# A GpSimd subtraction moved behind the FFN operand, and two reorderings around layer norms

**Profiler page.** The page is one execution under the profiler, slowest core; times in us unless marked ns, Lnnn a source line. Parts: engine busy times, 40 slices in busy tenths (PEclk is TensorE's granted clock), DMA queues, the critical chain, the costliest instruction groups (busy, mean ns, idle before and its releaser), DMA issues.

```text
span 251.1 us, 4195 instructions; the slowest of 8 cores (244.9 to 251.1 us)
## 1 busy us (share of the span) xinstructions
PE 226.8 (90%) x1599; PEld 160.8 (64%) x1600; DVE 151.2 (60%) x245; ACT 120.5 (48%) x193; POOL 73.6 (29%) x84
## 2 busy tenths in 40 slices
PE   5896999979399999999999999999993899999990
PEld 1464888657287775556555555545751899999980
DVE  7583697655049577768777777832379156424434
ACT  6746651032102216787685755688643564511211
POOL 8499866430000000204511610211127513500001
PEclk9997999999769999999999999999998699999997
DMA  6998035868978926092750500214089700000002
GB/s 166 216 343 285 3 61 145 241 184 170 201 277 169 167 55 243 4 229 76 201 125 4 127 4 0 61 69 129 3 281 296 303 0 0 3 0 0 4 0 84
DMA packets 13732, 30.92 MB, mean 123 GB/s; under 512 B 2380, under 2 KB 5708, under 8 KB 13584
## 3 DMA queue, kind: packets, MB, share of 16 engines
q1 hardware_dynamic: 13712, 30.65, 45.9%
HBM read 24.42 MB, written 5.77 MB: 120 GB/s over the span
## 4 chain that ended last, share of the span: by engine, by line
PE 66%; DMA 11%; SPq 7%; DVE 5%; POOL 4%; ACT 3%; issue 1%; DVEq 0%; ACTq 0%
PE ps_gu L1153 13%; PE ps_m L997 10%; PE ps_s L1028 10%; PE ps_y L1057 10%; PE ps_t L941 6%; PE ps_d L1162 6%; SPq L325 4%; DMA k_op<-k_parts 4%; DMA k_parts<-part_l 3%; DMA wqk_raw<-in_wqk 3%; PE ps_m L1110 2%; POOL wqk_l L458 2%; PE ps_m L1000 2%; DVE yq L877 1%; PE ps_qk L931 1%
## 5 line engine op out<-in xcount | busy, mean ns | idle before, releaser
L635 ACT ACTIVATE prob<-ps_s 128x512 f32<-128x512 f32 x96 | 52.0, 597 | 22.5 <-PE ps_s L1028 21.5
L770 DVE TENSOR_REDUCE neg<-ps_m 128x1 f32<-128x1024 f32 x32 | 38.7, 1220 | 17.7 <-PE ps_m L1000 17.6
L508 POOL TENSOR_SCALAR_AFFINE_SELECT prob<-prob 128x512 f32<-128x512 f32 x16 | 10.2, 639 | 105.4 <-ACT prob L635 105.4
L997 PE MATMUL ps_m<-k_op,q_op 104*128 104x512 f32 x96 | 34.1, 431 | 3.9 <-DMA k_op<-k_parts 3.9
L1028 PE MATMUL ps_s<-q_op,k_op 104*128 104x256 f32 (+1 forms) x128 | 34.6, 372 | 0.0
L1057 PE MATMUL ps_y<-prob,v 128*17 128x128 f32 (+1 forms) x480 | 28.0, 327 | 0.4 <-ACT y_sb L620 0.2
L997 PEld LDWEIGHTS ps_m<-k_op,q_op 104*128 104x128 f32 x96 | 17.6, 193 | 11.5 <-issue 4.7
L767 DVE TENSOR_REDUCE neg<-ps_m 128x2 f32<-128x1024 f32 x16 | 19.6, 1226 | 8.1 <-PE ps_m L1000 8.1
L1028 PEld LDWEIGHTS ps_s<-q_op,k_op 104*128 104x128 f32 x128 | 18.5, 191 | 5.2 <-ACT prob L635 3.0
L453 POOL TENSOR_TENSOR w_l<-w_raw,w_h 128x1536 fp32r<-128x1536 f32 x5 | 17.4, 3484 | 13.7 <-ACT w_h L553 13.7
L887 DVE TENSOR_TENSOR hf<-sl,ps_gu 128x256 f32<-128x256 f32 x11 | 4.6, 421 | 21.3 <-PE ps_gu L1153 21.3
(11 more groups left out here) (159 smaller groups left out, 432.7 us busy)
## 6 DMA issues: line engine op xcount, KB each, us to landing
w_raw<-in_w_ffn SPq DMA_DIRECT2D x11, 768.0 KB, 8.7
k_op<-k_parts SPq DMA_DIRECT2D x16, 256.0 KB, 5.4
xs<-in_x SPq DMA_DIRECT2D x8, 256.0 KB, 6.8
wqk_raw<-in_wqk SPq DMA_DIRECT2D x4, 512.0 KB, 11.4
k_parts<-part_h SPq DMA_DIRECT2D x8, 256.0 KB, 5.3
k_parts<-part_l SPq DMA_DIRECT2D x8, 256.0 KB, 3.9
k_op<-k_parts SPq DMA_DIRECT2D x16, 128.0 KB, 6.2
table<-in_tables SPq DMA_DIRECT2D x1, 1024.0 KB, 11.5
```

Source lines behind the costliest of these rows:

```text
L635: act.activation(prob[:, w % NPROB, pair], ps_s[:, (y - 1) % NS], ACT.Exp, scale=D ** -0.5).then_inc(s_exp, 1)
L770: nc.vector.tensor_reduce(neg[:, n % 2, which, pair, 1:2], ps_m[:, e % 2].rearrange("p b n -> p (b n)"), axis=AX.X, op=ALU.max, negate=Tru ...
L997: last = nc.tensor.matmul(to, q_op[:, s, PAIRS * n + pair, t * P:(t + 1) * P], keys[:, pair, half * BLK:(half + 1) * BLK], start=True, sto ...
```

**Starting point.**

| what | value |
|---|---|
| time, median of 3 runs | 252.71 us (251.71 to 253.19) |
| profiled execution, its time | 252.81 us |
| its span, slowest core (core 4) | 251.1 us; the cores 244.9 to 251.1 |
| TensorE matmul busy | 226.8 us (90%) |
| VectorE, ScalarE, GpSimd busy | 151.2, 120.5, 73.6 us |
| granted TensorE clock, 187 to 191.5 us | 1.00 |
| granted TensorE clock, 191.5 to 193 us | 0.93 |
| granted TensorE clock, 193 to 199.6 us | 0.50 |
| granted TensorE clock, 199.6 us to the end of the products | 1.00 |
| VectorE's `h_l` at 208.80 us, during a GpSimd subtraction (206.00 to 209.52) | 0.99 us |
| VectorE's `h_l` at 213.06 us, with GpSimd idle | 0.42 us |
| last matmul of the projection ends | about 185.3 us |
| last matmul (`ps_d`) starts | 244.28 us, 0.39 us long |

**Reference program.**

```python
x = x + layernorm(attention(layernorm(x)))   # x: 2 x 1024 x 512, 32 heads of 16, causal, RoPE, adapter prefix of 10
x = x + layernorm(ffn(layernorm(x)))         # ffn: (silu(x @ Wg.T) * (x @ Wu.T)) @ Wd.T, width 1376
# layernorm(x) = (x - mean) / sqrt(var + 1e-5), over the last axis of 512
```

**Change tried.** GpSimd waits, before its subtraction of chunk 3, until both halves of `x2T_l` are made. VectorE takes the statistics of the first projected tile before it turns the last piece of the second tile's attention output (`AT_END[3]`), where it took them behind it. ScalarE rounds chunk 3 between the centering of the first and of the second tile, where it did so behind both. In the tail VectorE takes the statistics of both tiles before it adds either residual.

```diff
@@ GpSimd
             for t in range(TILES):
                 inverse_deviation(x2_var, o_ve, o_rs, x2_rstd, t)
+            pool.wait_ge(x2_low, TILES)
             for f in range(3, NF, 2):
                 weights_low(f)
@@ ScalarE
             weights_high(2)
-            for t in range(TILES):
-                center_tile(ps_o[t], t, o_var, o_norm)
+            center_tile(ps_o[0], 0, o_var, o_norm)
             weights_high(3)
+            center_tile(ps_o[1], 1, o_var, o_norm)
             weights_high(4)
@@ VectorE
-            for entry in AT_END:
+            for entry in AT_END[:3]:
                 take(entry)
...
             dve.wait_ge(xr_in, 16 * TILES)
-            for t in range(TILES):
-                statistics(ps_o[t], t, o_ps, t + 1, o_step, o_var)
+            statistics(ps_o[0], 0, o_ps, 1, o_step, o_var)
+            take(AT_END[3])
+            statistics(ps_o[1], 1, o_ps, 2, o_step, o_var)
             residual_and_statistics()
...
             for t in range(TILES):
                 statistics(ps_d[:, t], t, d_ps, t + 1, d_step, d_var)
+            for t in range(TILES):
                 add_residual(t, d_norm, d_rstd, out_ready, 2)
```

**Estimate beforehand.** TensorE sets the time except at the attention-to-FFN turn, where the chain runs through VectorE, and in the tail. Turn 5.0 and tail 1.4 us, less 1.2 for risk: 252.7 - 6.4 + 1.2 = 247.5 us, range 245.7 to 250.2.

**Outcome.** Change in run time: -1.3%.

| what | before | after |
|---|---|---|
| time, median | 252.71 us (3 runs, 251.71 to 253.19) | 249.35 us (4 runs, 248.95 to 249.52) |
| ratio, 95% interval | | 0.9872 [0.9831, 0.9912] |
| profiled execution, its time | 252.81 us | 249.18 us |
| its span, slowest core | 251.1 us | 247.5 us |

Faster by 1.3% by the ratio, which is 3.2 us. Runs in which the cores of one die ran at a lower clock, as one of before did at 268.22 us, are left out of the times and ratios of this document. In both profiled executions core 4 is the slowest, so its rows can be set side by side. Chunks are counted from 0.

The account below looks back on a forecast made before the run.

Parts of the forecast that it names:

- The normalisation shrinks by 3.0 us: Turn from attention to FFN: the second normalisation of x2 on VectorE falls from 3534 to 547 ns, 3.0 us.
- TensorE idles too briefly to lose its clock, which gives 1.6 us: First FFN products: TensorE keeps its clock, so four groups shrink from 3.55 to 1.92 us, 1.6 us.
- The two GpSimd subtractions may run back to back and give 2 to 3 us back: Before TensorE needs VectorE's third-chunk subtraction: GpSimd going first returns 2 to 3 us; weighted nearly half, 1.2 us subtracted.
- The strongest way to a bad outcome: Before the third chunk: back-to-back subtractions hold VectorE, TensorE idles 2.7 us, clock halves some 3.5 us; about 252 us.
- The tail gives 1.4 us: Tail: the second tile's statistics start at TensorE's end, not after the first residual, so that tile ends 1.4 us earlier.
- The reordering ahead of the FFN gives 0: Ahead of the FFN: splitting the fourth chunk only fills ScalarE's idle time; statistics still wait for TensorE; about 0.
- the first product as forecast: Start of the FFN: the second normalisation shrinks by 3.0 us and the second transposes save about 0.4 us.

**Why the prediction was right in its direction and its range, and wrong in two steps.**

The main cause of the measured 3.2 us is one of order. GpSimd's subtraction of a weight chunk held VectorE off a normalisation that TensorE was waiting for: that instruction took 3.53 us and now takes 0.55, and the FFN's first product comes 3.4 us earlier. The subtraction was moved to where it does less harm, not to where it does none: with the next one it forms a 7 us block that holds VectorE again, and chunk 2 starts 2.5 us earlier in place of 3.4 (slowest core). The tail gives 1.2 us more.

- **The normalisation shrinks by 3.0 us.** Right: 3534 to 548 ns, and the new wait alone does it (two normalisations in 1.16 us in place of 4.15). That GpSimd holds VectorE off is told by the rows: instructions of VectorE with two operands in SBUF are held until GpSimd's is done (`h_l`, the low part of the FFN's gated product, 2.38 us in place of 0.42, ending 0.28 us behind GpSimd's pair; `w_l`, the low part of a weight chunk, 5.05 in place of 1.75), while `hf`, the gated product itself, with one operand in PSUM, takes 0.42 us in the middle of GpSimd's subtraction. The Trainium skill, page "SBUF — State Buffer", section "Who interferes with whom", states that a VectorE instruction with two SBUF inputs, or one in a two-port mode, contends with GpSimd for a shared port pair, that the loser fully blocks and that `tensor_scalar` can enter such a mode; the trace agrees, with these numbers.
- **TensorE idles too briefly to lose its clock, which gives 1.6 us.** This step failed, and it is most of what was missing. In the profiled execution four of eight cores, the slowest among them, still ran the first groups at the halved clock: 3.17 to 3.46 us for four groups in place of 1.98. And where the full clock was kept, it brought nothing, since those cores then waited 2.15 us for VectorE and reached chunk 2 after 9.53 us against 9.65. The prediction had added the clock and the blocking as separate terms of a sum; they are two paths to the same instruction, and only the longer one counts. Worse, on two of the four cores that kept the clock it fell right after that wait, and they took 1.5 us longer from chunk 2 to the last matmul (41.0 in place of 39.55). With four more warming products ahead all eight cores kept the clock in the first groups and still took 9.53 us, five of them lost it behind the wait, and the kernel measured 250.81 us.
- **The two GpSimd subtractions may run back to back and give 2 to 3 us back, at a chance of nearly half, so 1.2 us.** The mechanism was right and foreseen, its chance was too low: it happened on all 8 cores of the kernel after. Its price up to chunk 2 is 9.53 - 7.21 = 2.3 us on a core with the full clock and 9.65 - 8.70 = 0.95 us on one without, as a kernel with a second wait of GpSimd shows, which lets VectorE's subtraction of chunk 2 in between the two (248.05 us, ratio 0.9781 to the kernel before). That the 1.2 us subtracted come near the 0.95 of the slowest core is luck: they were half of a larger price.
- **The strongest way to a bad outcome: TensorE idles 2.7 us before chunk 2, and its clock halves again for some 3.5 us.** This was named outside the sum, with only 0.03 for a slower kernel. It came true on two of eight cores: TensorE idle for 2.15 us, then, on one of them, a granted clock of 0.50 for 2 us and of 0.66 for the next 2. With the new wait as the only change it came true on six of eight. In the profiled execution of the kernel after, the two were not among its slow cores (spans of 244.2 and 243.7 us, of up to 247.5), and nothing on record shows more than luck in that.
- **The tail gives 1.4 us.** The mechanism was right, the size 0.2 us too large: 4.57 us to 3.37 from the last matmul to the last residual, 1.2 us. The second tile's statistics start 1.35 us earlier, but from there to the last residual it takes 0.15 us longer. The second residual now stands directly behind the first, and GpSimd's step for the second tile takes 0.72 us in place of 0.55 beside VectorE's work; which of the two costs the 0.15 was not separated. With the tail reordering as the only change the ratio was 0.9948, 1.3 us.
- **The reordering ahead of the FFN gives 0.** Right: as the only change it ran at 1.0012 [0.9983, 1.0041], and VectorE still waits for TensorE's last projection product.

The sum was 6.4 us less 1.2 for the risk, 5.2. On the slowest core the measured terms are 3.4 for the first product as forecast, 0.1 for the clock in place of 1.6 (a distance of 8.77 us before, 8.70 on cores that lose the clock without meeting the pair), less 0.95 for the pair in place of 1.2, 1.2 for the tail in place of 1.4, and 0.1 lost on the way to the last matmul: 3.65 us, and 3.2 us by the ratio. The predicted 247.5 us was 1.9 us too fast, and the clock's term alone is 1.5 of it. The predicted range of 245.7 to 250.2 held 249.35.

**What to carry to other kernels.**

When an instruction that blocks another engine is moved off one critical wait, look up which instruction of that engine it will meet next, and what it then runs together with: a 3.5 us GpSimd subtraction became a 7 us block because the following one had meanwhile become ready. Two gains that end at the same wait are not added: take the longer of the two paths. Count also what the wait does to the clock behind it: of the cores on which TensorE idled 2.15 us here, most then ran at half clock for a while, which cost another 1.5 us. A wait between the two GpSimd instructions, on the VectorE result that must come first, was worth 0.95 to 2.3 us up to chunk 2, and only behind it did keeping TensorE's clock shorten the distance to chunk 2.

**What the runs showed of the hardware that was not expected.**

- With the same schedule and the same gaps (1.04 and 0.78 us idle around the transposes), the clock is kept on some cores and halved on others: 4 of 8 cores of the kernel after kept it, 7 of 8 with the new wait alone, 6 of 8 with the second wait. With the first gap at 0.18 us it was 8 of 8 in both kernels that had it. Why one core keeps it and its neighbour does not was not settled.
- One idle stretch of 2.15 us in TensorE, after 7 us at full clock, ended the same two ways. Over three kernels (the one after, the one with the new wait alone, the one with longer warming) 19 cores had this stretch; on 13 the clock then fell to one half, and these took 40.95 to 41.07 us from chunk 2 to the last matmul, where the other 6 took 39.54 to 39.56. With the second wait the stretch was gone, and none of 16 cores lost the clock there.
- Between two GpSimd subtractions one short VectorE instruction slips in when it is already waiting (`h_l` at 196.68 us, 0.46 us long, while the pair grew from 6.94 to 7.16 us), but the VectorE instruction behind it then loses to GpSimd's second one for its whole length (5.05 us in place of 1.75).
- Whichever VectorE instruction meets the block, chunk 2 starts at nearly the same place: with `h_l` late (2.38 us) and `w_l` free it comes 9.63 to 9.67 us after the first product, with `h_l` free and `w_l` late after 9.53. Only in the second case does TensorE idle long enough in one piece (2.15 us) for its clock to have fallen behind it; of the 5 cores with the first case in the same three kernels none lost it there.
